# Expert rows scattered straight to their tokens' places, and all shared units in front of the expert tiles

## The chip, the cores and the metric

The kernel runs on one core of one Trainium2 chip. The metric is the device time of one execution in microseconds. Three runs of the kernel before gave 516.47, 512.92 and 513.22 us, median 513.22 us. The core has five engines that run their own instruction queues side by side and wait for each other by semaphores: PE (TensorE, with its weight loads shown as PEld), DVE (VectorE), ACT (ScalarE), POOL (GpSimd) and SP (SyncE, which here only issues DMAs).

## The reference, cut to what matters

Two blocks of attention and feed-forward work on 1,024 tokens of 256 values. The change concerns the last step, the feed-forward part of the second block: every token goes through a shared network, and through one of eight experts that a router picks.

```python
logits = x @ router_w.T
top_vals, top_idx = jax.lax.top_k(logits, 1)          # one expert per token
scores = sigmoid(top_vals at top_idx, 0 elsewhere)
xr = x[None, :, :] * scores.T[:, :, None]
gate, up = jnp.split(jnp.einsum('eth,ehf->etf', xr, gate_up_proj), 2, axis=-1)
routed = jnp.einsum('etf,efh->eth', up * silu(gate), down_proj)
shared = silu(x @ shared_gate_w) * (x @ shared_up_w) @ shared_down_w
out = x_in + tanh(g_ffn[1]) * (shared + routed.sum(axis=0))   # x is layernorm(x_in)
```

## The kernel before, in words

All five queues are written out by hand; nothing reorders them. Tokens lie in 8 chunks of 128 (`c`), in `X` (the running result) and `XN` (the normalised tokens).

The routed part sorts tokens by expert. DVE computes for each token a slot (`slot`, `slot_i`) in a list of 15 tiles (`NT`) of 128 rows, each tile belonging to one expert. POOL scatters the scaled tokens to the DRAM tensor `dispatched` (8 indirect DMAs, L686). SP reads it back tile by tile (`load_tile`, L529). For each tile PE transposes it, multiplies by the expert's gate and up weights (`tile_up`, L2062), ACT and DVE form the hidden values, PE transposes those (`tile_turn`, L1595, whose helper also holds every other transpose) and multiplies by the down weights (`tile_down`, L2081). ACT copies the result out of PSUM to `yt` (L972), SP stores it at its slot in the DRAM tensor `expert_out` (L533). When all 15 stores have landed, POOL gathers for each chunk of tokens the row of each token (8 indirect DMAs, L691), and DVE adds it to `X` (L1583), after which SP writes the chunk to the output (L546).

The shared part is cut into units of 128 hidden columns and halves of 512 tokens: 8 of these unit halves belong to this layer, numbered `N0` to `N0 + 7`. One is `up` on PE (12 matmuls of 128x512, L1610 to L1612), a Silu on ACT (L807), `hidden` on DVE (L1277), `down_unit` on PE (8 matmuls, 4 in the program, L1726), and `combine` on DVE (4 additions into `X`, L1269). `down_unit(n)` waits for `combine(n - 1)`, since they share PSUM bank 4. Six of the eight (up to `NT0 = NALL - 2`) stand ahead of the tiles, in the time when tokens are scattered; `down_unit(NT0 - 1)` stands behind the first tile's `tile_up`. The last two stand at the end: their `up` around the last tile, their `down_unit` behind it.

The first layer's routed part has the same shape, but there an integer matrix product inverts the list of slots to a list of tokens (`sources_of_slots` L1231 on DVE, `sources` L1749 on PE), so that rows can be gathered by tile.

Of the kernel before, what the change touches and what calls it, by code (L numbers as in the profile page):

```python
# [22 lines left out]
P = 128  # L23
# [14 lines left out]
def program(nc, x, ctx_2048, g_xattn, g_ffn, w_router0, we1, we3, we2, ws1, ws3, ws2,  # L38
# [30 lines left out]
    with ExitStack() as es:  # L69
# [7 lines left out]
        xd = nc.dram_tensor("dispatched", [NT * P, D], F32)  # L77
        yd = nc.dram_tensor("expert_out", [NT * P, D], F32)
        xn_d = nc.dram_tensor("tokens0", [T, D], F32)
# [65 lines left out]
        cs0 = sb("cs0", [P, 1])  # L145
        score = sb("score", [P, C])
        ohb = sb("ohb", [P, C, E1], BF16)
        cnt = [sb(f"cnt{i}", [P, C, E1]) for i in range(4)]
# [69 lines left out]
        ht = [place(TB + 6144 + 2048 * i, f"ht{i}", [P, I1]) for i in range(2)]  # L218

        LA = SM + 40960  # L220
        at_pos = place(LA, "at_pos", [P, CK, P], F16)
# [26 lines left out]
        slots0 = lg  # L248
        expert_idx = tile_idx[:, 0:E0]

        ld = {n: sem("ld_" + n) for n in ("x", "ctx", "gates", "wq", "wp", "wkv", "rt0", "rt1", "bias", "bkv")}
# [106 lines left out]
        YG0 = 16 * TOPK0  # L358
        s_last = sem("s_last")
        s_xnd = sem("s_xnd")  # L360
        s_w0 = sem("s_w0")
# [53 lines left out]
        N0, NALL = NHALF * U0S, NHALF * (U0S + U1S)  # L415
        NT0 = NALL - 2

# [4 lines left out]
        def half_buf(n):  # L422


            return n % 2 if n < NT0 else (n + 1) % 2

        def half_free(n):

            return n - 1 if n < NT0 else (NT0 if n == NT0 else NT0 - 1)

        def down_bank(n):

            return 6 if n == NALL - 1 else 4

# [19 lines left out]
        def _(sp):  # L454
# [75 lines left out]

            def store_tile(i):
                sp.wait_ge(s_yt, i + 1)
                sp.dma_start(yd[i * P:(i + 1) * P, :], yt[i % 2][:]).then_inc(s_yst[i % 2], 16)  # L533

            sp.wait_ge(s_scat, 16 * C)
            load_tile(0)
            load_tile(1)
            for i in range(2, NT):
                sp.wait_ge(s_xtr, i - 1)
                load_tile(i)  # L540
                store_tile(i - 2)
            store_tile(NT - 2)
            store_tile(NT - 1)
            for c in range(C):
# [5 lines left out]
        def _(pool):  # L550
# [24 lines left out]
            for n, at in enumerate((0, NH, 64, 64 + NH)):  # L575
                pool.wait_ge(s_const2, 9 + n)
                nc.gpsimd.affine_select(out=selh[:], in_=selh[:], compare_op=ALU.not_equal, fill=1.0, base=-at,
                                        pattern=[[-1, NH], [0, P]], channel_multiplier=1).then_inc(s_const2, 1)

            pool.wait_ge(s_cv, 1)  # L580
# [103 lines left out]
            for c in range(C):  # L684
                pool.wait_ge(s_xs, c + 1)
                nc.gpsimd.indirect_dma_start(out=xd.ap(), out_offset=bass.IndirectOffsetOnAxis(ap=slot_i[:, c:c + 1], axis=0),  # L686
                                             in_=XN[:, c, :], in_offset=None).then_inc(s_scat, 16)
            for i in range(2):
                pool.wait_ge(s_yst[i], 16 * ((NT + 1 - i) // 2))
            for c in range(C):  # L690
                nc.gpsimd.indirect_dma_start(out=XN[:, c, :], out_offset=None, in_=yd.ap(),  # L691
                                             in_offset=bass.IndirectOffsetOnAxis(ap=slot_i[:, c:c + 1], axis=0))\
                    .then_inc(s_yg[c], 16)

        @block.scalar
        def _(act):
# [263 lines left out]
            for i in range(NT):  # L960
                act.wait_ge(s_gu, i + 1)
                if i >= 2:
                    act.wait_ge(s_th, i - 1)
                nc.scalar.activation(tsil[i % 2], ps[:, 2 * (i % 2), :], ACT.Silu).then_inc(s_tsil, 1)  # L964
                if i + 2 < NT:
                    tile_in(i + 2)
                if i == NT - 1:
                    hidden_silu(NT0)
                act.wait_ge(s_y, i + 1)
                if i >= 2:  # L970
                    act.wait_ge(s_yst[i % 2], 16 * (i // 2))
                nc.scalar.copy(yt[i % 2][:], ps[:, 6, 0:D]).then_inc(s_yt, 1)  # L972
            hidden_silu(NT0 + 1)

        @block.vector
        def _(dve):
# [572 lines left out]
            nc.vector.tensor_scalar(texp_i[:], texp[:], float(E1 - 1), None, ALU.min).then_inc(s_texp, 1)  # L1549

            for n in range(N0 + 3, NT0):
                hidden(n)
                combine(n - 1)
                if n == N0 + 4:
                    low_weights(U0S + 3)
            combine(NT0 - 1)

# [17 lines left out]

            hidden(NT0)
            hidden(NT0 + 1)
            for n in (NT0, NT0 + 1):
                combine(n)
                dve.wait_ge(s_comb, combined(n))  # L1580
                for c in range((n - NT0) * CH, (n - NT0 + 1) * CH):
                    dve.wait_ge(s_yg[c], YG0 + 16)
                    nc.vector.scalar_tensor_tensor(X[:, c, :], XN[:, c, :], tg[:, 3:4], X[:, c, :], ALU.mult, ALU.add)\  # L1583
                        .then_inc(s_last, 1)

        @block.tensor
        def _(pe):
# [126 lines left out]
            def down_unit(n):  # L1714

                (u, t), i = ORDER[n], half_buf(n)
                pe.wait_ge(s_h, n + 1)
                if n == NALL - 1:
                    pe.wait_ge(s_yt, NT)
                    pe.wait_ge(s_xtc, NT)  # L1720
                else:
                    pe.wait_ge(s_comb, combined(n - 1))
                for m in range(CH):
                    col = m * D
                    f = slice(m * P, (m + 1) * P)
                    ins = nc.tensor.matmul(ps[:, down_bank(n) + col // BANK, col % BANK:col % BANK + D],  # L1726
                                           hF[i][:, f], wd[u][:], start=True, stop=True)
                ins.then_inc(s_dn, 1)
# [16 lines left out]
            def sources(c):  # L1745

                pe.wait_ge(s_atc, c + 1)
                for q in range(c * TOPK0, (c + 1) * TOPK0):
                    ins = nc.tensor.matmul(ps[:, 1, 0:TILES0], at_pos[:, q, :], at_tile[:, q, :],  # L1749
                                           start=q == 0, stop=q == CK - 1)  # L1750
                if c == C - 1:
                    ins.then_inc(s_src, 1)

            norm_turn(0)
# [289 lines left out]
            for n in range(N0 + 3, NT0):  # L2044
                up(n)
                down_unit(n - 1)


# [35 lines left out]

            pe.wait_ge(s_slot, 1)
            pe.wait_ge(s_wg, 16 * E1)
# [11 lines left out]
            for i in range(NT):  # L2098
                if i + 1 < NT:
                    tile_up(i + 1, expert[i + 1], 0)  # L2100
                else:
                    pe.wait_ge(s_th, NT - 1)
                    up(NT0, (0,))
                tile_turn(i)
                if i + 1 < NT:
                    tile_up(i + 1, expert[i + 1], 1)
                else:
                    up(NT0, (1,))
                if i + 2 < NT:
                    expert[i + 2] = pe.value_load(texp_i[0:1, i + 2:i + 3], min_val=0, max_val=E1 - 1)  # L2110
                    tile_in(i + 2)
                tile_down(i, expert[i])
            pe.wait_ge(s_th, NT)
            up(NT0 + 1)
            pe.wait_ge(s_htc, NT)
            down_unit(NT0)
            down_unit(NT0 + 1)

# [22 lines left out]
```

## Time and profile before

| | us |
|---|---|
| median of three runs | 513.22 |
| the profiled execution, device time | 514.01 |
| its span in the trace | 512.3 |
| PE busy in the span | 392.2 |
| DVE, ACT, POOL busy | 296.7, 187.3, 173.2 |
| first tile's `tile_up` starts | 394.41 |
| last tile's result copied out | 491.97 |
| last addition to `X` starts | 506.55 |

The profile is a record of one execution. The page sums busy time per engine; the chain of waits goes back from the last instruction to whatever released it; the timeline lists instructions in order of time. Times in it count from the start of the span. The time of the execution is 1.71 us longer than the span.

### The profile page before, as it was taken

The page shows a single profiled execution, that of the slowest core. Times are in us where ns is not written, and L with a number is a line of the kernel's source. Part 1 is how long each engine was busy: PE and PEld are TensorE (multiplying, and loading weights), DVE is VectorE, ACT ScalarE, POOL GpSimd, SP SyncE. Part 2 cuts the span into 40 slices and gives each one's busy share as a digit, 9 for nine tenths or more (in the row PEclk, how much of TensorE's full clock was granted, in tenths as well). Part 3 has the DMA queues.
Part 4 walks back from the last instruction along what each step waited for, and adds up shares of the span by engine and source line. Part 5 has one row for each costly group of instructions (what it writes and reads, how often), then busy time and mean ns, then how long its engine had stood idle before and what let it go on. Part 6 is the DMA issues. An engine that isn't in the chain of part 4 may idle for free.

```text
span 512.3 us, 7305 instructions
## 1 busy us (share of the span) xinstructions
PE 392.2 (77%) x2252; PEld 267.6 (52%) x2252; DVE 296.7 (58%) x810; ACT 187.3 (37%) x376; POOL 173.2 (34%) x249
## 2 busy tenths in 40 slices
PE   2332699669999999814268978797788999999980
PEld 1221457458888878602134445354666565566660
DVE  3999448735566634798865587754784222222243
ACT  1761575614433332014247545555221111121210
POOL 9432553475555307777037010402032000000032
PEclk9999999969999999965569899999889999999995
DMA  7916820035556933331930400115402011111114
GB/s 232 305 60 198 255 72 2 0 104 165 165 148 156 130 105 92 104 102 46 414 127 1 165 0 2 32 33 183 146 31 83 9 51 44 41 42 41 32 57 129
DMA packets 46758, 52.54 MB, mean 103 GB/s; under 512 B 5017, under 2 KB 41633, under 8 KB 46722
## 3 DMA queue, kind: packets, MB, share of 16 engines
q1 hardware_dynamic: 42162, 39.62, 23.8%
q0 software_dynamic: 4560, 12.46, 10.1%
q8 instruction: 20, 0.33, 0.3%
q14 instruction: 16, 0.13, 0.1%
HBM read 38.83 MB, written 13.24 MB: 102 GB/s over the span
## 4 chain that ended last, share of the span: by engine, by line
PE 51%; DVE 26%; issue 7%; POOL 6%; DMA 5%; ACT 4%; POOLq 0%; DVEq 0%
PE ps L2062 10%; PE ps L1595 9%; PE ps L1801 8%; PE ps L2081 5%; DVE mx L1391 4%; PE ps L1817 4%; PE ps L1952 3%; POOL y L647 2%; PE ps L1610 2%; DVE X L1247 2%; PE ps L1611 2%; PE ps L1612 1%; DVE X L1269 1%; DVE stats L1015 1%; DMA CX<-in_ctx 1%
## 5 line engine op out<-in xcount | busy, mean ns | idle before, releaser
L2062 PE MATMUL ps<-WG,xtT 128*128 x120 | 58.1, 609 | 0.5 <-ACT xtT L955 0.5
L638 POOL DMA_INDIRECT x<-tokens,src_i x47 | 45.2, 962 | 30.7 <-PE ps L1595 26.1
L1801 PE MATMUL ps<-W,x0T 128*128 x188 | 50.2, 391 | 1.7 <-issue 1.7
L1391 DVE TENSOR_REDUCE mx<-ps 128x4 f32<-128x1024 f32 x32 | 38.7, 1221 | 19.7 <-PE ps L1909 19.6
L691 POOL DMA_INDIRECT XN<-expert_out,slot_i x8 | 7.7, 957 | 107.6 <-DMA expert_out<-yt 105.5
L1562 DVE TENSOR_TENSOR ht<-QC,ps 128x512 f32<-128x512 f32 x15 | 10.3, 688 | 54.1 <-ACT QC L964 54.1
L919 ACT ACTIVATE PT<-ps 128x1024 f32<-128x1024 f32 x32 | 32.8, 1027 | 22.9 <-PE ps L1931 22.8
L647 POOL DMA_INDIRECT y<-expert_out,slot_i x32 | 31.2, 976 | 27.4 <-DMA expert_out<-y 18.0
L1801 PEld LDWEIGHTS ps<-W,x0T 128*128 128x128 f32 x188 | 36.5, 196 | 7.0 <-issue 2.1
L1952 PE MATMUL ps<-PT,V 128*32 128x256 f32 x256 | 34.5, 389 | 2.4 <-DVE X L1434 1.2
L1328 DVE COPY h0T<-ps 128x128 f32<-128x128 f32 x47 | 13.7, 292 | 31.1 <-PE ps L1595 28.6
L2062 PEld LDWEIGHTS ps<-WG,xtT 128*128 128x128 f32 x120 | 22.2, 195 | 17.4 <-issue 16.6
L1610 PE MATMUL ps<-XH,wlo 128*128 128x512 f32 x64 | 28.4, 444 | 1.4 <-DVE XL L1152 1.4
L1817 PE MATMUL ps<-W,h0T 128*128 x94 | 28.8, 389 | 0.0
L2081 PE MATMUL ps<-WD,QXT 128*128 x120 | 28.4, 379 | 0.0
L1595 PE MATMUL ps<-ident_b,QC 128*128 128x128 bf16 x64 | 7.7, 286 | 25.7 <-DVE X L1269 11.2
L807 ACT ACTIVATE hF<-ps 128x512 f32<-128x512 f32 x16 | 9.6, 598 | 48.3 <-PE ps L1612 35.9
L1611 PE MATMUL ps<-XL,whi 128*128 128x512 f32 x64 | 26.3, 411 | 0.0
L834 ACT COPY y<-ps 128x256 f32<-128x256 f32 x47 | 17.5, 373 | 24.1 <-PE ps L1817 22.9
L1612 PE MATMUL ps<-XH,whi 128*128 128x512 f32 x64 | 26.2, 409 | 0.0
L827 ACT ACTIVATE g<-ps 128x128 f32<-128x128 f32 x47 | 13.1, 278 | 31.2 <-PE ps L1801 31.2
L955 ACT COPY xtT<-ps 128x256 f32<-128x256 f32 x15 | 5.6, 372 | 49.6 <-PE ps L1595 49.6
(313 smaller groups left out, 896.5 us busy)
## 6 DMA issues: line engine op xcount, KB each, us to landing
WG<-in_L_ffn_gate_up_proj SPq DMA_DIRECT2D x8, 1024.0 KB, 8.2
W<-in_L_ffn_we SPq DMA_DIRECT2D x48, 128.0 KB, 3.0
expert_out<-y SPq DMA_DIRECT2D x47, 128.0 KB, 2.2
WD<-in_L_ffn_down_proj SPq DMA_DIRECT2D x8, 512.0 KB, 8.1
dispatched<-QXT SPq DMA_DIRECT2D x1, 1920.0 KB, 8.3
xt<-dispatched SPq DMA_DIRECT2D x15, 128.0 KB, 2.1
expert_out<-yt SPq DMA_DIRECT2D x15, 128.0 KB, 1.7
CX<-in_ctx SPq DMA_DIRECT2D x1, 1024.0 KB, 5.9
```

The costliest lines, as they stand in the source:

```text
L638: nc.gpsimd.indirect_dma_start(out=x0[i % XBUF][:], out_offset=None, in_=xn_d.ap(), in_offset=bass.IndirectOffsetOnAxis(ap=src0_i[:, i:i + ...
L647: nc.gpsimd.indirect_dma_start(out=y4[:, c, k, :], out_offset=None, in_=yd0.ap(), in_offset=bass.IndirectOffsetOnAxis(ap=slot4_i[:, q:q + ...
L919: nc.scalar.activation(PT[n % 2][:].rearrange("p a m n -> p a (m n)"), ps[:, 2 + 2 * (n % 2):4 + 2 * (n % 2), :], ACT.Exp).then_inc(s_exp, 1)
L1391: nc.vector.tensor_reduce(mx[:, c2, 4 * q:4 * q + 4].rearrange("p (i two) -> p two i", two=2), ps[:, bank:bank + 2, :].rearrange("p a (i m ...
L1595: ins = nc.tensor.transpose(bank[0:cols, at:at + rows], src, idn[0:rows, 0:rows])
L1610: nc.tensor.matmul(o, lo, rhi, start=first, stop=False)
L1611: nc.tensor.matmul(o, hi, rlo, start=False, stop=False)
L1801: ins = nc.tensor.matmul(ps[:, i % 2, 0:2 * P], x0T[i % 2][:, k, :], W0[:, e, k, :], start=(k == 0), stop=(k == KC - 1))
L1817: nc.tensor.matmul(ps[:, 6 + i % 2, 0:D], h0T[i % 2][:], W0[:, e, 2, :], start=True, stop=True)\
L1952: ins = nc.tensor.matmul(o, V[:, b * CB + m, h * (DH + 1):h * (DH + 1) + 32], PT[n % 2][:, h % 2, m, :], start=(m == 0), stop=(m == CB - 1))
L2062: ins = nc.tensor.matmul(ps[:, 2 * (i % 2) + half, :], xtT[i % 2][:, k, :], WG[:, e, k, half * I1:(half + 1) * I1], start=(k == 0), stop=( ...
L2081: ins = nc.tensor.matmul(ps[:, 6, 0:D], htT[i % 2][:, j, :], WD[:, e, j, :], start=(j == 0), stop=(j == JI - 1))
```

## The change

The second output list disappears from the end. The new DRAM tensor `expert_rows` has T + NT*P rows: the first 1,024 are the tokens' places, the rest take the rows of slots that hold no token. Ahead of the tiles DVE and PE invert the list of slots: one-hot matrices `at_pos1` (8 of 128x128) and `at_tile1`, eight small matmuls in PSUM bank 7 (`rows_of_tiles`), and four DVE operations that make a list of 128 row numbers for each tile, `row1_i`. POOL then scatters each tile's `yt` with an indirect DMA as it comes (15), SP waits for all of them and reads `XN` back with 8 plain DMAs, and DVE adds as before. All eight shared unit halves stand in front of the tiles (`NT0 = NALL`).

```diff
-        NT0 = NALL - 2
+        NT0 = NALL
...
-            def store_tile(i):
-                sp.wait_ge(s_yt, i + 1)
-                sp.dma_start(yd[i * P:(i + 1) * P, :], yt[i % 2][:]).then_inc(s_yst[i % 2], 16)
...
-                store_tile(i - 2)
-            store_tile(NT - 2)
-            store_tile(NT - 1)
+            for i in range(2):
+                sp.wait_ge(s_yst[i], 16 * ((NT + 1 - i) // 2))
+            for c in range(C):
+                sp.dma_start(XN[:, c, :], y_rows[c * P:(c + 1) * P, :]).then_inc(s_rows[c], 16)
...
+            nc.gpsimd.iota(free_row[:], pattern=[[P, NT]], base=T + 1, channel_multiplier=1,
+                           allow_small_or_imprecise_dtypes=True).then_inc(s_const2, 1)
...
-            for i in range(2):
-                pool.wait_ge(s_yst[i], 16 * ((NT + 1 - i) // 2))
-            for c in range(C):
-                nc.gpsimd.indirect_dma_start(out=XN[:, c, :], out_offset=None, in_=yd.ap(),
-                                             in_offset=bass.IndirectOffsetOnAxis(ap=slot_i[:, c:c + 1], axis=0))\
-                    .then_inc(s_yg[c], 16)
+            pool.wait_ge(s_src0, 2)
+            for i in range(NT):
+                pool.wait_ge(s_yt, i + 1)
+                nc.gpsimd.indirect_dma_start(out=y_rows.ap(),
+                                             out_offset=bass.IndirectOffsetOnAxis(ap=row1_i[:, i:i + 1], axis=0),
+                                             in_=yt[i % 2][:], in_offset=None).then_inc(s_yst[i % 2], 16)
...
+            def rows_of_slots(c):
+
+                nc.vector.tensor_scalar(at_pos1[:, c, :], pos_idx[:], pos1[:, c:c + 1], token_idx1[:, c:c + 1],
+                                        ALU.is_equal, ALU.mult).then_inc(s_atc, 1)
+
+            step(nc.vector.tensor_scalar(tile1[:], slot[:], 1.0 / P, -0.498, ALU.mult, ALU.add))
+            step(nc.vector.tensor_scalar(tile1[:], tile1[:], ROUND_INT, -ROUND_INT, ALU.add, ALU.add))
+            nc.vector.tensor_tensor(at_tile1[:], tile_idx[:, 0:NT].unsqueeze(1).to_broadcast([P, C, NT]),
+                                    bc(tile1[:], NT), ALU.is_equal)
+            nc.vector.tensor_scalar(token_idx1, token_idx[:], 1.0, None, ALU.add)
+            step(nc.vector.scalar_tensor_tensor(pos1[:], tile1[:], -float(P), slot[:], ALU.mult, ALU.add))
             for n in range(N0 + 3, NT0):
                 hidden(n)
                 combine(n - 1)
                 if n == N0 + 4:
                     low_weights(U0S + 3)
+                for c in range(2 * (n - N0 - 3), min(2 * (n - N0 - 2), C)):
+                    rows_of_slots(c)
+                if n == NT0 - 1:
+                    dve.wait_ge(s_src, 2)
+                    dve.wait_ge(s_const2, 14)
+                    rows = ps[:, 7, 0:NT]
+                    step(nc.vector.tensor_scalar(row1[:], rows, 0.0, None, ALU.is_equal))
+                    step(nc.vector.tensor_tensor(row1[:], row1[:], free_row[:], ALU.mult))
+                    step(nc.vector.scalar_tensor_tensor(row1[:], rows, -1.0, row1[:], ALU.add, ALU.add))
+                    nc.vector.tensor_copy(row1_i[:], row1[:]).then_inc(s_src0, 1)
             combine(NT0 - 1)
...
-            hidden(NT0)
-            hidden(NT0 + 1)
-            for n in (NT0, NT0 + 1):
-                combine(n)
-                dve.wait_ge(s_comb, combined(n))
-                for c in range((n - NT0) * CH, (n - NT0 + 1) * CH):
-                    dve.wait_ge(s_yg[c], YG0 + 16)
+            dve.wait_ge(s_comb, combined(NT0 - 1))
+            for c in range(C):
+                dve.wait_ge(s_rows[c], 32)
...
+            def rows_of_tiles():
+
+                pe.wait_ge(s_slot, 1)
+                for c in range(C):
+                    pe.wait_ge(s_atc, C + c + 1)
+                    ins = nc.tensor.matmul(ps[:, 7, 0:NT], at_pos1[:, c, :], at_tile1[:, c, :],
+                                           start=c == 0, stop=c == C - 1)
+                ins.then_inc(s_src, 1)
...
                 up(n)
                 down_unit(n - 1)
+                if n == NT0 - 2:
+                    rows_of_tiles()
...
-            pe.wait_ge(s_slot, 1)
+            pe.wait_ge(s_src0, 2)
             pe.wait_ge(s_wg, 16 * E1)
...
-                else:
-                    pe.wait_ge(s_th, NT - 1)
-                    up(NT0, (0,))
                 tile_turn(i)
...
-            pe.wait_ge(s_th, NT)
-            up(NT0 + 1)
-            pe.wait_ge(s_htc, NT)
-            down_unit(NT0)
-            down_unit(NT0 + 1)
```

Line numbers of the changed kernel differ from those of the profile: there L1745 is the `down_unit` of L1726, L1633 to L1635 are the `up`, L1618 every transpose, L2092 `tile_up`. PE's queue just ahead of the tiles, before: the last `up` and `down_unit`, then the transposes of the first tiles (`xt`).

```order
L1610 MATMUL ps<-XH,wlo 128x512
L1611 MATMUL ps<-XL,whi 128x512
L1612 MATMUL ps<-XH,whi 128x512
L1726 MATMUL ps<-wd,hF 128x256 x4
L1595 MATMUL ps<-ident,xt 128x128 x4
```

The same place on PE in the change, from the last third of `up(N0 + 6)` on, with the nine middle matmuls of `up(N0 + 7)` between the two pieces:

```order
L1635 MATMUL ps<-XH,whi 128x512
L1745 MATMUL ps<-wd,hF 128x256 x4
L1778 MATMUL ps<-at_tile,at_pos 128x15 x8
L1633 MATMUL ps<-XH,wlo 128x512
L1634 MATMUL ps<-XL,whi 128x512
L1635 MATMUL ps<-XH,whi 128x512
```

```order
L1635 MATMUL ps<-XH,whi 128x512
L1745 MATMUL ps<-wd,hF 128x256 x4
L1618 MATMUL ps<-ident,xt 128x128 x4
L2122 TENSOR_LOAD texp_i
L2122 ISA x2
```

Two more unit halves stand ahead of the transposes, with the eight small matmuls between them. DVE's queue in the change, from `hidden(N0 + 6)` to the first tile (before, the `combine` of L1269 stood here eight times in a row, then the first tile's `ht`):

```order
L1283 TENSOR_TENSOR hF<-hF,ps 128x512
L1275 SCALAR_TENSOR_TENSOR X<-ps,tg,X 128x256 x4
L1559 TENSOR_SCALAR at_pos<-pos_idx,pos,ve 128x128 x2
L1283 TENSOR_TENSOR hF<-hF,ps 128x512
L1275 SCALAR_TENSOR_TENSOR X<-ps,tg,X 128x256 x4
L1579 TENSOR_SCALAR row<-ps 128x15
L1580 TENSOR_TENSOR row<-row,free_row 128x15
L1581 SCALAR_TENSOR_TENSOR row<-ps,row 128x15
L1582 CAST row_i<-row 128x15
L1275 SCALAR_TENSOR_TENSOR X<-ps,tg,X 128x256 x4
L1589 TENSOR_TENSOR ht<-QC,ps 128x512
```

The last pair of `at_pos1` stands behind `combine(N0 + 5)`, and the row numbers behind `combine(N0 + 6)`.

## Rows read from the trace of the kernel before

**Rows 1.** The chain of waits in order of time (start us, us, what), tiles' start.

```profile
387.99 2.41 DMA dispatched<-XN,slot_i
390.42 2.01 DMA xt<-dispatched
...
394.41 5.39 PE ps L2062 x8
...
406.47 1.73 PE ps L2081 x8
...
412.48 1.73 PE ps L2081 x8
```

**Rows 2.** The chain of waits, from the last tile to the end.

```profile
484.36 1.74 PE ps L2081 x8
...
488.28 5.93 issue
...
495.72 0.98 POOL XN L691
496.70 0.30 issue
...
503.26 3.26 DMA XN<-expert_out,slot_i
...
506.55 0.48 DVE X L1583
```

**Rows 3.** Timeline of PE ahead of the tiles (start us, us, engine, line, op).

```profile
382.65 0.58 PE L1610 MATMUL ps<-XH,wlo 128*128 128x512 f32 x1
...
385.65 1.89 PE L1726 MATMUL ps<-wd,hF 128*128 128x256 f32 x8
387.19 0.59 PE L1610 MATMUL ps<-XH,wlo 128*128 128x512 f32 x1
...
390.18 1.89 PE L1726 MATMUL ps<-wd,hF 128*128 128x256 f32 x8
392.57 0.41 PE L1595 MATMUL ps<-ident,xt 128*128 128x128 f32 x2 [0.49 <-DMA xt<-dispatched]
```

**Rows 4.** Timeline of DVE in the same stretch.

```profile
382.48 0.28 DVE L1548 TENSOR_REDUCE texp<-tcmp 128x15 f32<-128x120 f32 x1
382.79 0.17 DVE L1549 TENSOR_SCALAR texp_i<-texp 128x15 int32<-128x15 f32 x1
382.88 0.68 DVE L1277 TENSOR_TENSOR hF<-hF,ps 128x512 f32<-128x512 f32 x1
383.48 1.65 DVE L1269 SCALAR_TENSOR_TENSOR X<-ps,tg,X 128x256 f32<-128x256 f32 x4
...
392.11 1.66 DVE L1269 SCALAR_TENSOR_TENSOR X<-ps,tg,X 128x256 f32<-128x256 f32 x4 [0.41 <-PE ps L1726]
```

**Rows 5.** First layer's list inversion, instructions writing or reading `at_pos` (min/median/max ns).

```profile
L1231 DVE TENSOR_SCALAR at_pos<-pos_idx,pos,token_idx x32: 301/305/803, 85.9 to 96.3; 128x128 f16<-128x128 f16 x32
...
L1749 PE MATMUL ps<-at_tile,at_pos x32: 182/183/186, 99.2 to 100.0; 128*128 128x47 f16 x32
```

**Rows 6.** Timeline of PE, ACT, DVE at the last tile.

```profile
487.78 0.66 PE L1595 MATMUL ps<-ident,ht 128*128 128x128 f32 x4 [0.27 <-DVE ht L1562]
...
488.47 0.69 DVE L1569 COPY QXT<-ps 128x512 f32<-128x512 f32 x1 [0.75 <-PE ps L1595]
...
489.67 1.89 PE L2081 MATMUL ps<-WD,QXT 128*128 x8
...
491.60 0.37 ACT L972 COPY yt<-ps 128x256 f32<-128x256 f32 x1 [1.13 <-PE ps L2081]
```

**Rows 7.** The page's DMA issues (KB each, median us from issue to landing).

```profile
xt<-dispatched SPq DMA_DIRECT2D x15, 128.0 KB, 2.1
...
CX<-in_ctx SPq DMA_DIRECT2D x1, 1024.0 KB, 5.9
...
dispatched<-XN,slot_i POOLq DMA_INDIRECT x8, 2.4
XN<-expert_out,slot_i POOLq DMA_INDIRECT x8, 3.1
```

**Rows 8.** Busy time by stretch (us, five engines' busy, granted clock, DMA share, GB/s).

```profile
213.20:215.30 2.10, 0.07 (x2) 0.03 (x1) 2.10 (x6) 0.60 (x1) 1.49 (x3) 1.00 0.40 113
215.30:216.00 0.70, 0.70 (x3) 0.64 (x4) 0.66 (x2) 0.00 (x0) 0.70 (x1) 1.00 0.44 111
...
392.00:395.40 3.40, 1.88 (x7) 0.89 (x7) 1.66 (x4) 0.74 (x2) 0.00 (x0) 0.99 0.28 79
395.40:398.80 3.40, 3.40 (x6) 1.36 (x5) 0.00 (x0) 0.00 (x0) 0.00 (x0) 0.51 0.00 0
```

More of the change, by code:

```diff
@@ L77, in program @@
         xd = nc.dram_tensor("dispatched", [NT * P, D], F32)
-        yd = nc.dram_tensor("expert_out", [NT * P, D], F32)
+        y_rows = nc.dram_tensor("expert_rows", [T + NT * P, D], F32)
         xn_d = nc.dram_tensor("tokens0", [T, D], F32)
@@ L146, in program @@
         score = sb("score", [P, C])
+        tile1 = sb("tile1", [P, C])
+        pos1 = sb("pos1", [P, C])
+        free_row = sb("free_row", [P, NT])
+        row1 = sb("row1", [P, NT])
+        row1_i = sb("row1_i", [P, NT], U32)
         ohb = sb("ohb", [P, C, E1], BF16)
@@ L218, in program @@
         ht = [place(TB + 6144 + 2048 * i, f"ht{i}", [P, I1]) for i in range(2)]
+        at_pos1 = place(TB + 10240, "at_pos1", [P, C, P], F16)
+        at_tile1 = place(TB + 12288, "at_tile1", [P, C, NT], F16)
         LA = SM + 40960
@@ L249, in program @@
         expert_idx = tile_idx[:, 0:E0]
+        token_idx1 = ve[:]
         ld = {n: sem("ld_" + n) for n in ("x", "ctx", "gates", "wq", "wp", "wkv", "rt0", "rt1", "bias", "bkv")}
@@ L359, in program @@
         s_last = sem("s_last")
+        s_rows = [ld[n] for n in ("x", "ctx", "wq", "wp", "wkv", "rt0", "rt1", "bkv")]
         s_xnd = sem("s_xnd")
@@ L422, in half_buf @@
         def half_buf(n):
-            return n % 2 if n < NT0 else (n + 1) % 2
+            return n % 2
         def half_free(n):
-            return n - 1 if n < NT0 else (NT0 if n == NT0 else NT0 - 1)
+            return n - 1
         def down_bank(n):
-            return 6 if n == NALL - 1 else 4
+            return 4
         def kv_bank(c):
@@ L966, in _ @@
                     tile_in(i + 2)
-                if i == NT - 1:
-                    hidden_silu(NT0)
                 act.wait_ge(s_y, i + 1)
@@ L972, in _ @@
                 nc.scalar.copy(yt[i % 2][:], ps[:, 6, 0:D]).then_inc(s_yt, 1)
-            hidden_silu(NT0 + 1)
         @block.vector
@@ L1574, in _ @@
                 tile_hidden_out(i)
-            hidden(NT0)
-            hidden(NT0 + 1)
-            for n in (NT0, NT0 + 1):
-                combine(n)
-                dve.wait_ge(s_comb, combined(n))
-                for c in range((n - NT0) * CH, (n - NT0 + 1) * CH):
-                    dve.wait_ge(s_yg[c], YG0 + 16)
-                    nc.vector.scalar_tensor_tensor(X[:, c, :], XN[:, c, :], tg[:, 3:4], X[:, c, :], ALU.mult, ALU.add)\
-                        .then_inc(s_last, 1)
+            dve.wait_ge(s_comb, combined(NT0 - 1))
+            for c in range(C):
+                dve.wait_ge(s_rows[c], 32)
+                nc.vector.scalar_tensor_tensor(X[:, c, :], XN[:, c, :], tg[:, 3:4], X[:, c, :], ALU.mult, ALU.add)\
+                    .then_inc(s_last, 1)
         @block.tensor
@@ L1717, in down_unit @@
                 pe.wait_ge(s_h, n + 1)
-                if n == NALL - 1:
-                    pe.wait_ge(s_yt, NT)
-                    pe.wait_ge(s_xtc, NT)
-                else:
-                    pe.wait_ge(s_comb, combined(n - 1))
+                pe.wait_ge(s_comb, combined(n - 1))
                 for m in range(CH):
@@ L2100, in _ @@
                     tile_up(i + 1, expert[i + 1], 0)
-                else:
-                    pe.wait_ge(s_th, NT - 1)
-                    up(NT0, (0,))
                 tile_turn(i)
@@ L2106, in _ @@
                     tile_up(i + 1, expert[i + 1], 1)
-                else:
-                    up(NT0, (1,))
                 if i + 2 < NT:
```

## The prediction, made before the changed kernel ran

> **What bounds the kernel now.** I read the chain of waits first. Up to 390 us it is other work that the change leaves alone. From there on [rows 1] it runs through the scatter of tokens (the last of eight issued at 387.99), the read of the first tile (390.42) and, from 394.41, PE alone: tile after tile every 6.01 us (406.47 to 412.48), with no wait. In the tile loop PE is the bound, so nothing that is moved ahead of it or behind it can hide inside it. At the end [rows 2] PE leaves the chain: after the last store has landed, POOL gathers eight times at 0.98 + 0.30 = 1.28 us, the last gather lands 3.26 us after its start, and one addition of 0.48 closes. The timeline [rows 3] shows what PE does ahead of the tiles: one unit half every 387.19 - 382.65 = 4.54 us, and the last one ends at 390.18 + 1.89 = 392.07, 0.50 before the first tile's transposes (392.57), whose tile had just arrived. So PE has half a microsecond to spare there, not the nine of two unit halves.
>
> **The two unit halves moved to the front.** 2 x 4.54 = 9.1 us ahead of the tiles, all on the path, since the tile's arrival covers only that 0.5, which I count below. What they were worth at the end: PE needed them there while POOL gathered, so behind the last tile they cost nothing, and the last tile loses only a cover (next part). **+9.1.**
>
> **DVE's five new operations behind `texp_i`** stand ahead of `hidden(N0 + 3)`. A dependent step takes its duration and 0.03 (382.48 + 0.28 to 382.79) [rows 4]; four of about 0.20 and a 128x120 one of about 0.25 make 1.0 us. `combine(N0 + 2)` began at 383.48 and took 1.65; a microsecond later it ends at 386.15, and `down_unit(N0 + 3)`, which waits for it, stood at 385.65 [rows 3]. PE is 0.5 to 0.6 late and makes it up nowhere. **+0.6**, between 0 (if DVE catches up) and 1.0.
>
> **The eight small matmuls.** They are cheap: 32 of them went by in 0.8 us, 99.2 to 100.0 [rows 5]. Their wait is not. The last two need `at_pos1` of chunks 6 and 7, which DVE writes behind `combine(N0 + 5)`, and that waits for the `down_unit` just ahead of them on PE. From the end of that `down_unit`: 0.04 and 1.66 for the combine [rows 4], 2 x 0.305 for the pair [rows 5], about 0.15 for the last matmuls and the wake, 2.46 us, and behind PE stands `up(N0 + 7)`. Without the wait an `up` begins 0.35 before the `down_unit`'s recorded end (387.19 against 385.65 + 1.89) [rows 3]. **+2.8.** The other pairs of `at_pos1` (0.6 each) and the iota on POOL lie in time that these engines have left over: DVE waits 0.41 for PE even in its tightest iteration [rows 4]; with that cover gone a pair would cost up to 0.6.
>
> **PE's new wait ahead of the tiles** (`s_src0`): the transposes of the first tile use the bank from which the row numbers are read. From the end of `down_unit(N0 + 6)`: 0.04 + 1.66 for `combine(N0 + 6)`, four operations of 0.20, 0.05 to wake, 2.55, where before it was 0.50. Queued behind PE's wait are both tiles' transposes and with them ACT's copies. **+2.1.** The reads of `xt` have long landed by then.
>
> **The last tile.** Its transposes still wait for ACT and DVE and start where they did (487.78) [rows 6]. DVE's copy ends at 489.16; before, `tile_down` had to wait for half an `up` and began at 489.67. **-0.5.**
>
> **The end.** From the copy of the last result (491.60 + 0.37 = 491.97) to the end of the last addition (506.55 + 0.48 = 507.03) it was 15.1 us. Now: POOL wakes and issues (0.5, no row for this wake; from 0 to the 0.8 that I allow), the scatter lands in 2.4, the first of SP's reads in 2.1 [rows 7], and DVE adds eight times 0.485 = 3.9, since reads of 128 KB are issued faster than DVE adds. 8.9 us. **-6.2.** Bounds: a scatter could take the gather's 3.1, and eight reads together the 5.9 of a 1,024 KB load plus one addition instead of 6.0: that and the wake give 4.9 at the worst, 6.8 at the best. Transfers to the output are bunched now, but each still has only the last behind it. The Trainium skill (DMA: Bandwidth & Descriptors, Rules for kernel authors) wants at least 1 MiB per DMA for bandwidth, which speaks against eight pieces of 128 KB. The nearest rows, 5.9 for one and 2.1 for an eighth, put one large read at 5.9 + 3.9 = 9.8 until the last addition, eight small ones at 6.0, so by that rule's own remedy the end would cost 3.8 more. That a large transfer moves more per microsecond, the trace does show: 1,024 KB in 5.9 against 128 KB in 2.1 [rows 7].
>
> **The clock.** PE's granted clock fell to half (0.51, its lower level of 1.2 GHz) at 395.4, after a stretch in which PE had little but four transposes, and came back at 398.8 [rows 8]: the eight wide matmuls of the first `tile_up` took 5.39 where two lots of 1.72 are usual [rows 1], 1.9 us lost. Before 215.3 PE had nothing for 2 us, and the clock stayed at 1.00 [rows 8]. The change makes three thin stretches: 2.8 us at the small matmuls, 4.4 us before the first `tile_up` (2.3 before), and 3.1 us around the last tile's transposes (486.10 to 489.2), which an `up` had filled. The first lies between the two cases seen. One more fall than before is the likeliest, at somewhat less than the 1.9 that a full one costs. **+1.5**, from -1.9 (even the fall of before is gone) to +3.9 (two more).
>
> Sum: 9.1 + 0.6 + 2.8 + 2.1 - 0.5 - 6.2 + 1.5 = +9.4. The profiled execution took 514.01 (its span and 1.71), so 523.4; the median of the runs shown is 0.8 under that execution, so **522.6 us**.
>
> **Rivals.**
> - **Stalls that don't come (not slower by 1%).** If DVE runs far enough ahead that PE finds `at_pos1` and the row numbers ready, both waits (2.8 and 2.1) and the falls that follow (1.5) go: 522.6 - 6.4 = 516.2. The point from which it decides: less than 2.2 us of the 6.4 may stay, to be under 518.3. Against it: DVE's combine can't begin before PE's `down_unit` ends, and the pair stands behind it.
> - **Two or three falls of the clock.** Same path, 1.9 more each: 524.5 to 526.4. For it: the fall at 395.4 needed only 2.3 us of thin work.
> - **The end saves nothing.** If the eight reads come one by one at a pace like the gathers' 1.28, the last lands 0.5 + 2.4 + 2.1 + 7 x 1.28 = 14.0 after the copy, and with its addition 14.5, a saving of 0.6: 522.6 + 5.6 = 528.2. Against it: plain DMAs need no work of POOL's.
> - **Scatters hold the tile loop.** ACT reuses a `yt` after two tiles, 12.0 us; a scatter of 2.4 to 3.1 fits four times. Were it to take 13, each pair of tiles would lose 1, some 7 us: 529 to 530. The Trainium skill (SBUF — State Buffer, SBUF: two separate sides) says that GpSimd can't write descriptors while a DVE operation holds their shared port; by that rule each scatter would be late by a DVE operation, 0.7 us, at most. No row here shows it held: the gathers at the end, with DVE adding beside them, kept 0.95 to 0.98.
> - **The tail wins (faster).** It needs the front to cost under 1 us beyond what the end gives back, though 9.1 for the units alone is over the best end of 6.8 + 0.5: 511 at most, if the chip gives back the fall as well.
>
> **How the numbers follow.** A measurement here can tell about 1% from no change: under 508.1, up to 518.3, over. Chances: the forecast as summed, with none or one extra fall, 0.60 (519.5 to 524.5, all slower); two or three falls 0.22 (slower); the end saves nothing 0.04 and the loop held 0.02 (slower); stalls that don't come 0.10 (0.09 within 1%, 0.01 slower); the tail wins 0.02 (faster). So faster 0.02, same 0.09, slower 0.89. The range reaches from 518.0 (forecast less 1.5 for the clock, 0.6 for DVE, 0.6 for the end, and the 1.9 of the old fall) to 526.2 (two falls more, or 1.3 worse at the end with one); it leaves out 0.16 at both ends.
>
> **What would show it.** In the changed kernel's timeline: `down_unit(N0 + 3)` waits for DVE about 0.6; PE idles about 2.4 in front of or inside the small matmuls, released by `at_pos`, and about 2.5 in front of the `xt` transposes, released by `row_i`'s copy; the first `tile_up` starts at 409.0 (394.41 + 14.6); tiles stay at 6.01; from the last copy of `yt` to the end of the last addition 8.9 us; clock slices below 1 after the thin stretches. I am wrong if the first `tile_up` starts before 406, if the tile period changes, or if the end takes over 11.

## The result, and the profile after

The changed kernel took 521.55 us in the median of 4 runs (519.31 to 522.70), beside 513.53 for four runs of the kernel before. The ratio is 1.0158, with a 95% interval of 1.0116 to 1.0201: slower by 8.1 us, where 522.6 in a range of 518.0 to 526.2 was forecast. The profiled execution took 522.70, its span 521.0, both 8.7 over those of before.

Timeline of PE in the changed kernel, ahead of the tiles (start us, us, engine, line, op; in brackets the idle time before it and what ended it):

```profile
384.47 0.58 PE L1633 MATMUL ps<-XH,wlo 128*128 128x512 f32 x1
...
388.12 1.97 PE L1745 MATMUL ps<-wd,hF 128*128 128x256 f32 x8 [0.50 <-DVE X L1275]
389.74 0.58 PE L1633 MATMUL ps<-XH,wlo 128*128 128x512 f32 x1
...
394.26 0.58 PE L1633 MATMUL ps<-XH,wlo 128*128 128x512 f32 x1
...
398.98 0.30 PE L1778 MATMUL ps<-at_tile,at_pos 128*128 128x15 f16 x6
401.11 0.41 PE L1778 MATMUL ps<-at_tile,at_pos 128*128 128x15 f16 x2 [1.84 <-DVE at_pos L1559]
401.43 0.47 PE L1633 MATMUL ps<-XH,wlo 128*128 128x512 f32 x1
...
404.31 1.89 PE L1745 MATMUL ps<-wd,hF 128*128 128x256 f32 x8
408.66 0.44 PE L1618 MATMUL ps<-ident,xt 128*128 128x128 f32 x2 [2.46 <-DVE row_i L1582]
...
410.53 5.23 PE L2092 MATMUL ps<-WG,xtT 128*128 x8 [0.47 <-ACT xtT L964]
```

This is where the time goes in. One unit half to the next is 4.52 us (389.74 to 394.26), as before [rows 3]; only the first pitch is longer (384.47 to 389.74), where DVE's five new operations hold the `down_unit` by 0.50. Then PE stands twice, 1.84 for the last pair of `at_pos1` and 2.46 for the row numbers. What DVE did in those two waits:

```profile
399.18 1.66 DVE L1275 SCALAR_TENSOR_TENSOR X<-ps,tg,X 128x256 f32<-128x256 f32 x4 [0.41 <-PE ps L1745]
400.75 0.52 DVE L1559 TENSOR_SCALAR at_pos<-pos_idx,pos,ve 128x128 f16<-128x128 f16 x2
...
406.24 1.66 DVE L1275 SCALAR_TENSOR_TENSOR X<-ps,tg,X 128x256 f32<-128x256 f32 x4 [0.41 <-PE ps L1745]
407.82 0.16 DVE L1579 TENSOR_SCALAR row<-ps 128x15 f32<-128x15 f32 x1
...
408.43 0.17 DVE L1582 CAST row_i<-row 128x15 uint32<-128x15 f32 x1
```

Both times the operation that PE wants stands behind a `combine` of 1.66, and that waited for PE's own `down_unit`. Busy time by stretch (us, five engines' busy in the order PE, PEld, DVE, ACT, POOL, granted clock, DMA share, GB/s):

```profile
406.20:408.60 2.40, 0.00 (x1) 0.00 (x0) 2.26 (x8) 0.00 (x0) 0.00 (x0) 1.00 0.00 0
408.60:410.50 1.90, 0.85 (x4) 0.40 (x4) 0.00 (x1) 0.74 (x2) 0.00 (x0) 0.93 0.18 61
410.50:414.00 3.50, 3.47 (x5) 1.64 (x6) 0.00 (x0) 0.00 (x0) 0.00 (x0) 0.55 0.14 42
414.00:418.00 4.00, 4.00 (x15) 2.54 (x14) 0.48 (x2) 0.60 (x1) 0.00 (x0) 1.00 0.00 0
...
505.20:508.60 3.40, 3.27 (x8) 2.14 (x8) 0.00 (x0) 0.05 (x1) 0.00 (x0) 0.59 0.00 0
```

The clock falls at the first `tile_up`, as before [rows 8], and a second time at the last tile, near half of 2.4 GHz both times. The end, all engines:

```profile
503.72 0.66 PE L1618 MATMUL ps<-ident,ht 128*128 128x128 f32 x4 [1.68 <-DVE ht L1589]
504.42 0.69 DVE L1596 COPY QXT<-ps 128x512 f32<-128x512 f32 x1 [0.75 <-PE ps L1618]
...
505.25 3.27 PE L2111 MATMUL ps<-WD,QXT 128*128 x8 [0.87 <-DVE QXT L1596]
508.55 0.37 ACT L979 COPY yt<-ps 128x256 f32<-128x256 f32 x1 [5.61 <-PE ps L2111]
509.20 0.96 POOL L700 DMA_INDIRECT expert_rows<-yt,row_i  x1 [5.52 <-ACT yt L979]
511.64 3.64 SPq L550 DMA_DIRECT2D XN<-expert_rows  x8
513.72 2.88 DVE L1606 SCALAR_TENSOR_TENSOR X<-XN,tg,X 128x256 f32<-128x256 f32 x6 [8.61 <-DMA XN<-expert_rows]
...
516.83 0.88 DVE L1606 SCALAR_TENSOR_TENSOR X<-XN,tg,X 128x256 f32<-128x256 f32 x2 [0.23 <-DMA XN<-expert_rows]
```

In the rows: copy done at 508.92, scatter at 509.20, first read issued 2.44 later, first addition at 513.72, the last one done at 517.7 (516.83 and 0.88 for two). That is 8.8 us where before it was 15.1 [rows 2, 6]. What sets the pace of the eight additions is the reads. SP issues one every 0.43 + 0.04 = 0.47 us, and the chain of waits goes back from an addition to its read and from there through SP's issues:

```profile
513.42 0.43 SPq L550
513.86 0.04 issue
...
514.37 2.44 DMA XN<-expert_rows
516.81 0.03 issue
516.83 0.48 DVE X L1606
```

An addition lasts 0.48, but it needn't wait for the end of the one before: with all its data there, DVE does eight in 3.25 us, one per 0.40 (shown with one read below). Here the eight take 4.0.

Behind the last addition 5.3 us of the span were left before and 3.3 are left now. The chain of waits says nothing of this: before, its last row ends at 507.03 in a span of 512.3 [rows 2]. The instructions of the line that ends the program do. Kernel before, then after (engine, op, count, duration ns, start us):

```profile
L69 POOLq DRAIN  x1: 17837/17837/17837, 494.2 to 494.2; - x1
...
L69 SPq COMPARE_BRANCH  x1: 33/33/33, 508.8 to 508.8; - x1
```

```profile
L69 POOLq DRAIN  x1: 9598/9598/9598, 509.0 to 509.0; - x1
...
L69 SPq COMPARE_BRANCH  x1: 33/33/33, 520.6 to 520.6; - x1
```

Before, SP had seen the last output land at 508.8, and POOL's closing DRAIN ran to 494.2 + 17.8 = 512.0: the program ended with POOL. Now the DRAIN ends at 518.6 and SP at 520.6: it ends with the last store.

### The profile page after: what moved, and what is told of

It reads as the page before. It is cut to its first block, busy times and chain, and to the rows that moved or that the text cites. A ratio compares the mean times of both kernels' runs of the same rounds, so it can differ in the third digit from the quotient of the medians.

```text
span 521.0 us, 7342 instructions
## 1 busy us (share of the span) xinstructions
PE 395.7 (76%) x2260; PEld 269.2 (52%) x2260; DVE 299.9 (58%) x827; ACT 187.3 (36%) x376; POOL 179.9 (35%) x257
## 4 chain that ended last, share of the span: by engine, by line
PE 58%; DVE 27%; issue 5%; ACT 4%; DMA 3%; POOL 2%; SPq 0%; DVEq 0%; POOLq 0%
PE ps L2092 10%; PE ps L1618 9%; PE ps L1829 8%; PE ps L2111 5%; DVE mx L1397 4%; PE ps L1845 4%; PE ps L1633 4%; PE ps L1635 3%; PE ps L1634 3%; PE ps L1980 3%; PE ps L1745 2%; PE ps L1733 2%; DVE X L1275 2%; DVE X L1253 1%; DVE stats L1021 1%
## 5 line engine op out<-in xcount | busy, mean ns | idle before, releaser
L2092 PE MATMUL ps<-WG,xtT 128*128 x120 | 57.9, 607 | 0.5 <-ACT xtT L964 0.5
L700 POOL DMA_INDIRECT expert_rows<-yt,row_i x15 | 14.4, 958 | 105.0 <-ACT yt L979 105.0
L2092 PEld LDWEIGHTS ps<-WG,xtT 128*128 128x128 f32 x120 | 22.3, 196 | 17.1 <-issue 16.4
L2111 PE MATMUL ps<-WD,QXT 128*128 x120 | 29.8, 393 | 0.9 <-DVE QXT L1596 0.9
L1633 PE MATMUL ps<-XH,wlo 128*128 128x512 f32 x64 | 28.2, 441 | 1.4 <-DVE XL L1158 1.4
L1618 PE MATMUL ps<-ident_b,QC 128*128 128x128 bf16 x64 | 7.3, 275 | 26.3 <-DVE X L1275 11.2
L1635 PE MATMUL ps<-XH,whi 128*128 128x512 f32 x64 | 26.4, 412 | 0.0
L2111 PEld LDWEIGHTS ps<-WD,QXT 128*128 128x128 f32 x120 | 22.4, 196 | 4.2 <-issue 1.6
## 6 DMA issues: line engine op xcount, KB each, us to landing
WD<-in_L_ffn_down_proj SPq DMA_DIRECT2D x8, 512.0 KB, 8.2
```

The lines of the kernel that those rows point to most:

```text
L1618: ins = nc.tensor.transpose(bank[0:cols, at:at + rows], src, idn[0:rows, 0:rows])
L1633: nc.tensor.matmul(o, lo, rhi, start=first, stop=False)
L1635: return nc.tensor.matmul(o, hi, rhi, start=False, stop=last)
L2092: ins = nc.tensor.matmul(ps[:, 2 * (i % 2) + half, :], xtT[i % 2][:, k, :], WG[:, e, k, half * I1:(half + 1) * I1], start=(k == 0), stop=( ...
L2111: ins = nc.tensor.matmul(ps[:, 6, 0:D], htT[i % 2][:, j, :], WD[:, e, j, :], start=(j == 0), stop=(j == JI - 1))
```

## Experiments

Each was run beside the kernel before; ratios are against it, on the same chip. The chip is not the same for all of them, so that a difference of medians between two kernels carries the difference of chips as well.

**The change again**, the same file, for a second execution and a tighter ratio.

> The change itself, once more, as the base for the other runs. Theory S (the sum of the prediction, re-read from the trace of after): 521.5, in the trace the first tile_up near 409 to 411, the wait for at_pos about 1.8, the wait for row_i about 2.5. Theory U (part of the 1.8 us by which the profiled execution was already late at the routing of the second layer belongs to the change): each trace of this kernel is 1 us or more late at the transposes of x near 352 against before. If S holds that lateness is chance and differs from trace to trace.

521.36 us, ratio 1.0177 (1.0131 to 1.0223). In this execution the last `tile_down` took 1.99 us, not 3.27: the fall of the clock at the last tile is not in every execution. The one at the first `tile_up` is (5.39).

**Only the units moved**: the kernel before with all eight unit halves in front, stores and gathers as they were. The main lines of the edit:

```diff
-        NT0 = NALL - 2
+        NT0 = NALL
...
-                    up(NT0, (0,))
...
-            up(NT0 + 1)
...
-            down_unit(NT0)
-            down_unit(NT0 + 1)
```

> The kernel before with all eight shared unit halves ahead of the tiles; the stores in slot order and the eight gathers at the end are kept. Theory S: +9.1 for two unit halves, -0.4 at the last tile, up to +1.4 if the clock falls there, and nothing back at the end, which hangs on POOL's gathers and not on PE: before + 8.7 to 10, some 522.5 to 523.5. Rival V (PE's two down_unit and DVE's two combines at the end held the end up as well): the end gets shorter too, before + 5 or less.

521.02 us, ratio 1.0178 (1.0121 to 1.0235), +8.3 over the kernel before beside it (512.7). So the units alone cost what the whole change costs, and the new tail pays for its own waits and no more. The theory's 9.1 less 0.5, and a fall at the last tile, were to give a little more; in its trace the fall at the first tile is absent and the one at the last is there:

```profile
403.17 3.70 PE L2051 MATMUL ps<-WG,xtT 128*128 x8 [0.56 <-ACT xtT L955]
```

```profile
496.30:499.30 3.00, 2.84 (x8) 1.85 (x8) 0.00 (x0) 0.06 (x1) 0.00 (x0) 0.67 0.00 0
```

**The row numbers made in the tile loop**: the change, with DVE's operations behind the first two tiles' own and PE's eight matmuls behind the second tile's transposes (in PSUM bank 4; the part of DVE is left out here).

```diff
-                if n == NT0 - 2:
-                    rows_of_tiles()
...
-            pe.wait_ge(s_src0, 2)
+            pe.wait_ge(s_slot, 1)
...
                 tile_turn(i)
+                if i == 1:
+                    rows_of_tiles()
```

> The change, but the row numbers are worked out inside the tile loop: DVE's operations behind the hidden values of tiles 0 and 1, the eight small matmuls behind the transposes of tile 1, in bank 4. Theory S: the three waits of PE (0.7, 2.6, 2.0) go, nothing takes their place, DVE and POOL have idle time in the loop: 521.5 - 5.3 = 516.2, less 0 to 1.9 more if the clock then falls less often. Rival W (a wait that goes is replaced: the scatters of the first tiles come late and hold yt, or the loop's period grows): 519 or more, period of a tile over 6.01 for the first tiles.

514.42 us, ratio 1.0022 (0.9992 to 1.0052): 7 us less than the change. PE's timeline shows the small matmuls without a wait, and the first `tile_up` at full clock:

```profile
399.76 0.38 PE L1619 MATMUL ps<-ident,xt 128*128 128x128 f32 x2
...
401.61 3.70 PE L2091 MATMUL ps<-WG,xtT 128*128 x8 [0.50 <-ACT xtT L964]
...
415.88 0.35 PE L1779 MATMUL ps<-at_tile,at_pos 128*128 128x15 f16 x8
```

The transposes begin 0.17 before the recorded end of the `down_unit` ahead of them. The three waits (0.7, 2.6, 2.0) make 5.3, the fall of the clock 1.5. The 3.5 us of work that DVE got in the loop cost next to nothing there: from the first tile's `tile_down` to the second's it is 6.29 (411.81 to 418.10), 0.28 more than the 6.01 of all others, by PE's small matmuls. Against the kernel with only the units moved, which has the old tail, it is 6.6 us faster: that is what the new tail is worth by the medians.

**Scatter by tile, last two units at the end**: the kernel above, with `NT0 = NALL - 2` and the tail of the kernel before.

```diff
-        NT0 = NALL
+        NT0 = NALL - 2
...
-            dve.wait_ge(s_comb, combined(NT0 - 1))
-            for c in range(C):
-                dve.wait_ge(s_rows[c], 32)
+            for n in (NT0, NT0 + 1):
+                combine(n)
+                dve.wait_ge(s_comb, combined(n))
+                for c in range((n - NT0) * CH, (n - NT0 + 1) * CH):
+                    dve.wait_ge(s_rows[c], 32)
```

> As rows_in_loop, but with the last two unit halves at the end again, as before the change: the scatter as the tiles come alone. Theory S: the front costs nothing; from the last copy of yt to the last addition 2.9 + 2.1 and then DVE's chain of 4 additions, combine, 4 additions (first combine done at about +5.8): +11.3 instead of 15.1, and the program ends about 2.5 after it instead of 5.3, since POOL's closing drain no longer ends last: before - 6.6, 506.9. Rival X (the saving at the end needs DVE free of the two combines): under 3 us saved, 510.5 or more.

506.80 us, ratio 0.9876 (0.9830 to 0.9921), where 506.9 was expected: faster than both kernels. The saving against the kernel before beside it is 5.9 where 6.6 was expected. In its trace it is 10.8 us from the last copy to the end of the last addition, and the program ends with SP's last store again, not with POOL's DRAIN (493.9 + 9.6 = 503.5):

```profile
L69 POOLq DRAIN  x1: 9595/9595/9595, 493.9 to 493.9; - x1
...
L69 SPq COMPARE_BRANCH  x1: 33/33/33, 506.7 to 506.7; - x1
```

A second time, beside the kernel with six fillers below:

> scatter_units_end once more, as the base for the run beside it and as a second measurement of the fastest version: 506.8 again, 0.988 of before.

507.31 us, ratio 0.9903 (0.9865 to 0.9940).

**Both combines ahead of the additions**, in the kernel above.

```diff
             hidden(NT0 + 1)
+            combine(NT0)
+            combine(NT0 + 1)
             for n in (NT0, NT0 + 1):
-                combine(n)
                 dve.wait_ge(s_comb, combined(n))
```

> As scatter_units_end, but DVE does both combines of the shared units before the eight additions, instead of 4 additions between them. Theory S: the second combine, 1.6 us, stood between the additions while reads landed; now additions follow the reads as they land: last addition ends near 502.8 on the clock of that trace instead of 504.7, the program 1.9 sooner, 504.9. Rival: the drain of POOL (ends 9.4 after the last scatter's start) now ends last, under 1.5 us saved.

507.49 us, ratio 0.9869 (0.9825 to 0.9913): no gain, where 504.9 was expected. The recorded rival, that POOL's DRAIN would end last, isn't it either: it ends at 501.4 in a span of 505.3. PE and DVE at its end:

```profile
492.01 0.96 POOL L700 DMA_INDIRECT expert_rows<-yt,row_i  x1 [4.50 <-ACT yt L981]
...
493.96 3.62 PE L1758 MATMUL ps<-wd,hF 128*128 128x256 f32 x16
...
495.88 3.39 DVE L1278 SCALAR_TENSOR_TENSOR X<-ps,tg,X 128x256 f32<-128x256 f32 x8 [0.41 <-PE ps L1758]
499.19 3.25 DVE L1615 SCALAR_TENSOR_TENSOR X<-XN,tg,X 128x256 f32<-128x256 f32 x8
```

DVE has no idle time from 495.88 to its last addition at 502.44, 10.4 us behind the scatter's start, against 10.5 in the other order. With the units at the end, it is DVE's 16 operations behind PE that bound the tail; their order doesn't matter.

**PE kept busy in the thin stretches**: the change, with 30 matmuls more whose results nobody reads (7 in the wait inside the small matmuls, 9 in the wait for `row_i`, 2 behind each pair of transposes, 6 and 4 around the last tile's).

```diff
+            def fill(k, bank):
+                for _ in range(k):
+                    nc.tensor.matmul(ps[:, bank, :], whi[0][:, 0:P], XH[:, 0, 0:BANK], start=True, stop=True)
...
+            fill(9, 2 * half_buf(NT0 - 2))
             pe.wait_ge(s_src0, 2)
```

> The change, with idle stretches of PE filled by matmuls whose result nobody reads (128x512, 0.234 us each): 7 between the sixth and seventh of the small matmuls, 9 ahead of the wait for row_i, 2 behind each of the first two tiles' transposes, 6 ahead of and 4 behind the last tile's transposes. None is on the path if it fits. Theory S (falls of the clock were 1.8 at the first tile_up and 1.4 at the last tile_down of the profiled execution of after): change - 2 to - 3.2, about 518.7, and in the trace the first tile_up takes about 3.5 instead of 5.2, the last tile_down 1.9 instead of 3.3. Rival F (the falls come from something else than PE's thin stretches, or the fillers delay what waits): change + 0 to 1, or the two durations unchanged.

518.86 us, ratio 1.0087 (1.0057 to 1.0118): 2.5 to 2.7 less than the change by the medians, 0.7 to 0.9% by the ratios, with more work on PE. Both of PE's waits still end with the same DVE operations; what is gone are the two falls. Busy time by stretch, and PE's timeline:

```profile
405.30:410.00 4.70, 4.26 (x20) 2.67 (x18) 2.33 (x9) 0.74 (x2) 0.00 (x0) 1.00 0.07 15
410.00:413.50 3.50, 3.49 (x9) 1.63 (x9) 0.00 (x0) 0.00 (x1) 0.00 (x0) 1.00 0.18 54
```

```profile
503.26 1.99 PE L2119 MATMUL ps<-WD,QXT 128*128 x8
```

**The same in the fastest kernel**: six such matmuls ahead of the first tile, where PE has its transposes.

> scatter_units_end with six unread matmuls of 128x512 around the first two tiles' transposes (2 ahead of, between and behind them). Theory S: the fall of the clock at the first tile_up (5.39 us in the trace of scatter_units_end against 3.7 where it stays up) goes in nearly every execution: 1.7 less, 505.1; no other stretch changes. Rival F: the fall comes in few executions of that kernel anyway, or the fillers delay the transposes: under 0.5 less.

506.15 us, ratio 0.9879 (0.9841 to 0.9917), 1.2 under the same kernel without them beside it. The first `tile_up` takes 3.69 us instead of 5.39. The size is between the two expectations, and the two intervals overlap: the trace shows the fall gone, the medians hardly.

**One read of 1,024 KB** in place of the change's eight.

```diff
-            for c in range(C):
-                sp.dma_start(XN[:, c, :], y_rows[c * P:(c + 1) * P, :]).then_inc(s_rows[c], 16)
+            sp.dma_start(XN[:], y_rows[0:T, :].rearrange("(c p) d -> p c d", p=P)).then_inc(s_rows[0], 16)
```

> The change, with XN read back by one DMA of 1,024 KB instead of eight of 128 KB. Theory S: lands after 5.7 to 5.9 like the 1,024 KB load at the start, then 8 additions of 0.485: last addition ends 9.7 after the read's issue instead of 5.7, change + 4.0, 525.5. Rival M (a large transfer uses the engines better, the eight were bound by SP's issue of 0.47 each): lands within 4.2, change + 2.4 or less.

524.04 us, ratio 1.0202 (1.0168 to 1.0236): 2.5 to 2.7 over the change by the medians, but the two intervals overlap, so the size rests on the traces. The chain of waits, and the timeline behind it:

```profile
507.98 5.66 DMA XN<-expert_rows
```

```profile
513.73 3.25 DVE L1605 SCALAR_TENSOR_TENSOR X<-XN,tg,X 128x256 f32<-128x256 f32 x8 [10.99 <-DMA XN<-expert_rows]
```

From the issue to the end of the last addition it is 9.0 us (507.98 to 516.98), against 6.1 with eight reads (511.64 to 517.7). These 2.9 are seven additions of 0.40 that no longer run while data arrives. From the first read's issue to the end of the span it is 11.8, against 9.3 and 9.4 in the two executions of the change: 2.4 to 2.5 more, as by the medians. Neither theory had it right. The read landed after 5.66, as the first said; but the first took 0.485 for each of DVE's additions, which is 0.08 too much when the data is there, and 5.7 for the end with eight reads, which is 6.1. In the change the additions start from 513.7 to 517.2 (duration, first and last start):

```profile
L1606 DVE SCALAR_TENSOR_TENSOR X<-XN,tg,X x8: 480/484/486, 513.7 to 517.2; 128x256 f32<-128x256 f32 x8
```

The Trainium skill (DMA: Bandwidth & Descriptors, Rules for kernel authors) wants 1 MiB per DMA for bandwidth. Singly that holds here: 1,024 KB in 5.66 us, 128 KB in 2.2. But the eight small ones are in flight together, and the last has arrived by 517.2, when the eighth addition starts, 5.6 us behind the first issue; so the large one brings the same data no sooner, and a consumer that works chunk by chunk ends later with it.

**No additions**: the kernel before without its eight last additions; the routed part is missing from the output, and SP stores as the units are added, then waits for the gathers. It asks what ends the program. SP's part of the edit:

```diff
-                sp.wait_ge(s_last, c + 1)
+                sp.wait_ge(s_comb, combined(NT0 + c // CH))
                 sp.dma_start(tok(out)[:, c, :], X[:, c, :]).then_inc(s_out, 16)
+            for c in range(C):
+                sp.wait_ge(s_yg[c], YG0 + 16)
```

> The kernel before with the eight additions of XN to X left out (the routed part is missing from the output); the eight gathers run as before, the output is stored as soon as the shared part is in. Theory D (the program's end hung on POOL's closing drain, which ends 8.8 after the last gather's start, 512.03 in the trace of before, and not on SP's last wait at 508.8): time as before, 512.7, drain ending last. Rival C (the end hangs on the chain gather, addition, store that the chain of waits shows): SP is through about 1 to 2 us earlier and so is the program, 1 to 2 us less.

515.09 us, ratio 1.0013 (0.9981 to 1.0044). SP is through at 508.9 and the program ends at 514.5 all the same:

```profile
L69 POOLq DRAIN  x1: 17830/17830/17830, 496.4 to 496.4; - x1
...
L69 SPq COMPARE_BRANCH  x1: 33/33/33, 508.9 to 508.9; - x1
```

By these six traces the DRAIN's end goes by the last indirect DMA's start: 8.8 us behind the last gather here (505.49 to 514.27), in the kernel before (503.26 to 512.03) and with the units in front (510.42 to 519.23); 9.3 to 9.4 behind the last scatter (509.20 to 518.6 in the change, 497.76 to 507.13 with the rows in the loop, 494.12 to 503.47 with the units at the end as well). Before, then, the additions and the stores at the end cost nothing: POOL's DRAIN covered them.

## Why the prediction was right

The total was right within the range, 1.1 us over the measured median. Two of its steps were not, and what they missed is partly made up by others: the sum is better than its parts. By its steps, from the two traces:

| step | predicted | measured |
|---|---|---|
| two unit halves to the front | +9.1 | +9.0 (their pitch); +8.3 in time, alone |
| DVE's five operations | +0.6 | +0.7 |
| small matmuls' wait | +2.8 | +2.6 |
| wait for `row_i` | +2.1 | +2.0 |
| last tile | -0.5 | -0.4 |
| clock, one fall more | +1.5 | +1.2 (+1.4 and -0.2), in one of three executions |
| the end, to the last addition | -6.2 | -6.3 |
| behind the last addition | nothing | -2.0 |
| ahead of all this | nothing | +1.8 |
| sum | +9.4 | +8.7 (rounding 0.1) |

- **The front** came out as worked out, each wait where it was named and released by what was named. The first `tile_up` started at 410.53, 16.1 later than before, not 14.6: 14.3 are the four terms, and 1.8 was late already when `texp_i`'s unit began (384.47 against 382.65), behind code that the change leaves alone. At one place of PE there (365 us) ten other executions of these kernels stood from 0.6 earlier to 1.8 later than the profile of before, the kernel without additions, whose code up to there is that of before, by 1.8. So it is an execution's own scatter, and bounds what one pair of traces can tell: without the 1.8 the measured terms give 6.9, where the medians differ by 8.0 and 8.6.
- **The end** to the last addition came out at 8.8 against 8.9, but its last part by luck. "DVE adds eight times 0.485 = 3.9, since reads of 128 KB are issued faster than DVE adds" has the bound the wrong way round: DVE can add one chunk per 0.40, SP issues a read per 0.47, and the eight additions took 4.0 because they waited for reads. Two errors cancel. POOL started the scatter 0.28 behind the copy, where 0.5 had been allowed.
- **The step that failed** is one that the sum had at nothing: that with the transfers to the output "each still has only the last behind it", and so the end of the program stays as far behind the last addition as it was. It stood 5.3 us behind it before, for a reason that is no transfer: POOL's DRAIN. The change takes the gathers off POOL's end, the DRAIN ends 2.0 ahead of SP, and 2.0 us more are gained (3.3 behind the last addition). With it the sum would have been +7.4. The row was there to be read: the chain of waits before ended 5.3 short of the span, far more than the 2.4 us in which an output of 128 KB lands, and nothing was made of it.
- **The clock.** One fall more came in the profiled execution (3.27 against 1.89 us at the last `tile_down`), and not in the two others with this code up to there: 1.99 in the second execution and with one read. Fillers that take away both falls save 2.5 to 2.7 us, 1.5 to 1.7 of it at the first tile. "The likeliest" was too strong; the term is about +0.5 on average over the three traces, which is little to go by. It fell at the last tile and not, as one of the three thin stretches might have made it, at the small matmuls. A full fall at the first `tile_up` costs 1.7 (5.39 against 3.70), not the 1.9 that the prediction took. What decides between fall and none is open: with the units moved alone, the first `tile_up` took 3.70, and with the same code ahead of the tiles it took 5.39 and 3.70 in different executions of the kernels with the units at the end.
- **The rivals.** The stalls came, so that one falls; the kernel with the rows in the loop shows what it would have been worth, 7.0, where 6.4 was put on it. The scatters did not hold the loop: tiles start `tile_down` at 422.42, 428.43, 434.44, still 6.01 apart, and the scatters take 0.96 each, also where a DVE operation runs beside one. The reads at the end come 0.47 apart, not 1.28. The 511 put beside the last rival doesn't follow from its own terms: 513.2 + 9.1 - 7.3 - 1.9 is 513.1.

Why it is slower, then: the change's two halves are of opposite worth. The tail is 6.3 + 2.0 = 8.3 shorter by the pair of traces (6.6 by the medians of the two experiments that differ in little else), but the two unit halves that were free behind the last tile cost 9.1 in front; and the row numbers, on PE's path only because of where they stand, cost 5.3 and the clock. Kept with the units at the end and the rows in the loop, the scatter makes the kernel 1.0 to 1.2% faster than before, with intervals that end at 0.6 and 0.8%.

## What to carry to other kernels

Work that hides in a tail of DMA latency isn't free anywhere else: price what covers it before moving it. A small product with a round trip between two engines belongs where both have slack (inside the loop), not at the seam where each waits for the other's last long operation. And before pricing a tail by the last useful instruction, look at what stands between it and the end of the span: an engine's closing DRAIN can be the real end. A consumer's own pace has to be read where its data is there; a row that contains waits for the producer hides which of the two is the bound.

## What the hardware showed that was not expected

- POOL's closing DRAIN ends 8.8 us behind the start of the last indirect gather and 9.3 to 9.4 behind the last indirect scatter, though those land in 3.3 and 2.4 us. It ended the program in all three kernels that gather at the end, and doesn't show at the end of the chain of waits.
- Thirty matmuls that nobody reads made a kernel about 2.5 us faster: the granted clock was 1.00 instead of 0.55 at the first tile.
- Additions of 128x256 last 0.48 us each, but eight in a row take 3.25, one per 0.40. Eight reads of 128 KB, issued by SP 0.47 apart (0.43 and 0.04) and landing in 2.2 each, are therefore just too slow for DVE: its eight additions take 4.0.
- Eight reads of 128 KB in flight together bring 1,024 KB in at most 5.6 us, one read of 1,024 KB in 5.66.
